# Feed-forward: the last chained product of a tile issued in the next tile's turn, with another order of refills and unpacking

## The edit

The products of a tile come in the order 0, 1, then product 6 of the tile before, then 2, 3, 4, 5; the bank of products 4 and 5 is exchanged (4 to `B`, 5 to `X`), so that two products stand between all links. `b1` gets two buffers, and the second gate writes into `hb` directly. The low parts of weight pieces 5 and 6 are made in the tile's own turn, and so the load of the weights after next waits for the middle of a turn. GpSimd normalises first, then makes the sums of the weights, then those of h, and those of x one pair of tiles later; two of the seven refills get their low part on GpSimd. The transposes come after product 5 and no longer after product 3. The refills are loaded earlier. For the down-projection the first four tiles of v are loaded and unpacked one tile earlier, each tile of v from the fifth on gets a buffer of its own for its scales (`sc2`), shifting and scaling are a stage apart, and the low parts of v are made one stage later.

```diff
-    A11, S1, S2, A12, S3, S4, A22 = range(7)
+    A11, S1, S2, A12, S4, S3, A22 = range(7)
...
+    order = []
+    for u in range(LAST):
+        order += [(u, 0), (u, 1)] + ([(u - 1, 6)] if u else []) + [(u, p) for p in (2, 3, 4, 5)]
+    order += [(LAST, 0), (LAST, 1), (LAST - 1, 6), (LAST, 2), (LAST, 3)]
...
-    REFILL = [S2, S3, S4, A11, S1, A22, A12]
+    REFILL = [S2, S4, S3, A11, S1, A12, A22]
...
+    LOW_BY = "VGVVVVG"
...
             def load_v_scale(tile, j):
-                if tile:
+                if 0 < tile < 4:
                     sp.wait_ge(s["v_scaled"], tile)
+                buffer = sc2[0 if tile < 4 else j]
...
# sync engine, turn of a tile
+                    if hf == 1 and LAST - 4 <= u < LAST:
...
+                        load_v(u - LAST + 4, u - LAST + 4)
+                        load_v_scale(u - LAST + 4, u - LAST + 4)
+                    if hf == 0 and u == LAST - 1:
+                        load_refill(0)
+                        load_refill(1)
                     if u < LAST - 1 or hf == 0:
                         sp.wait_ge(s["w_lo"], n_w(hf, u) + (3 if u == LAST else 7))
                         load_w((u + 2) % NT, e)
-                    if hf == 1 and u >= LAST - 3:
-                        load_v(u - LAST + 3, u - LAST + 3)
-                        load_v_scale(u - LAST + 3, u - LAST + 3)
...
# sync engine, down-projection
+                if c < 5 and hf == 0 and st == 1:
+                    sp.wait_ge(s["v_lo"], c * 7 + 7)
...
+                    for j in range(2 * width(c + 1)):
+                        load_v(4 * c + 4 + j, j)
+                        load_v_scale(4 * c + 4 + j, j)
...
# GpSimd, turn of a tile
-                    if e == 0 and (m or hf):
-                        h_sums(hf if m else 0, m - 1 if m else PAIRS - 1)
-                    if after:
-                        w_sums(*after)
                     if prepared(hf, u) is not None and e:
                         normalise(prepared(hf, u))
                     if after:
+                        w_sums(*after)
+                    if e == 0 and (m or hf):
+                        h_sums(hf if m else 0, m - 1 if m else PAIRS - 1)
+                    if hf == 0 and e and m % 2 == 1 and 3 <= m <= 9:
+                        x_sums(4 + (m - 3) // 2, xr)
+                    if hf == 0 and u == LAST - 1:
+                        refill_low(1)
+                    if after:
                         w_last_sum(*after)
-                    if prepared(hf, u) is not None and e and m % 2 == 0:
-                        x_sums(3 + m // 2, xr)
+                    if hf == 0 and u == LAST:
+                        refill_low(6)
...
# ScalarE, turn of a tile (after)
+            def full(hf, u, turned):
...
+                nc.scalar.activation(a0[:, :], X[f % 2], ACT.Copy).then_inc(s["r1"], 1)
+                w_high(hf, u, 5)
+                act.wait_ge(s["mm"], n_mm(hf, u, 1))
...
+                nc.scalar.activation(b1[f % 2][:, :], B, ACT.Copy).then_inc(s["p5"], 1)
+                if turned is not None:
+                    copy_x(turned)
+                if u:
+                    second_gate(hf, u - 1)
+                w_high(hf, u, 6)
+                w_high(hf, u + 1, 0)
+                act.wait_ge(s["mm"], n_mm(hf, u, 2))
+                nc.scalar.activation(b0[:, :], X[f % 2], ACT.Copy).then_inc(s["r2"], 1)
...
+                w_high(hf, u + 1, 1)
+                w_high(hf, u + 1, 2)
...
# VectorE, turn of a tile (after)
+            def full(hf, u, ahead):
...
+                if u:
+                    second_sum(hf, u - 1)
+                unpack(hf, u + 1)
+                w_low(hf, u, 5)
+                if u:
+                    second_h(hf, u - 1)
+                w_low(hf, u, 6)
                 for p in range(3):
-                    w_low(*after, p)
+                    w_low(hf, u + 1, p)
...
# VectorE, down-projection
-                if c < 5 and hf == 0 and 2 <= st < 2 + 2 * width(c + 1):
-                    v_unpack(4 * c + 4 + st - 2)
-                if c < 5 and hf == 1:
-                    v_low(c + 1, st)
+                if c < 5 and hf == 0:
+                    for tile in range(4 * c + 4, 4 * c + 4 + 2 * width(c + 1)):
+                        if st == 2 + tile % 4:
+                            v_shift(tile)
+                        if st == 3 + tile % 4:
+                            v_scale(tile)
+                if c and hf == 0 and st == 0:
+                    v_low(c, 6)
+                if c < 5 and hf == 1 and st:
+                    v_low(c + 1, st - 1)
...
# TensorE
-                for u in range(LAST):
-                    full(hf, u, prepared(hf, u) if u % 2 else None)
-                last_tile(hf)
+                for u, p in order:
+                    if u < LAST:
+                        step(hf, u, p)
+                    else:
+                        last_step(hf, p)
+                    if p == 5 and u % 2 and prepared(hf, u) is not None:
+                        transpose(prepared(hf, u))
```

More of the change, by code:

```diff
@@ L979, in feed_forward_phase, with n_mm @@
     s = {n: sem("f_" + n) for n in names}
+    order = []
+    for u in range(LAST):
+        order += [(u, 0), (u, 1)] + ([(u - 1, 6)] if u else []) + [(u, p) for p in (2, 3, 4, 5)]
+    order += [(LAST, 0), (LAST, 1), (LAST - 1, 6), (LAST, 2), (LAST, 3)]
+    place_of = {which: n + 1 for n, which in enumerate(order)}
     def n_w(hf, u):
         return hf * 150 + u * 7
-    def n_mm(hf, u):
-        return hf * 151 + u * 7
+    def n_mm(hf, u, p):
+        return hf * len(order) + place_of[u, p]
     def n_full(hf, u):
@@ L1067, in load_v_scale @@
             def load_v_scale(tile, j):
-                if tile:
+                if 0 < tile < 4:
                     sp.wait_ge(s["v_scaled"], tile)
+                buffer = sc2[0 if tile < 4 else j]
                 for a in range(2):
                     half = slice(a * 64, a * 64 + 64)
-                    sp.dma_start(sc2[half, :], s2[tile * 2 + a:tile * 2 + a + 1, :].to_broadcast([64, D])).then_inc(
+                    sp.dma_start(buffer[half, :], s2[tile * 2 + a:tile * 2 + a + 1, :].to_broadcast([64, D])).then_inc(
                         s[f"v_in{j}"], 16)
             def load_acc(q):
-                sp.wait_ge(s["mm"], n_mm(1, LAST) + q + 1)
+                sp.wait_ge(s["mm"], n_mm(1, LAST, q))
                 sp.dma_start(acc[:, 4 * q:4 * q + 4, :], x2[4 * q:4 * q + 4, :, :].rearrange(
@@ L1083, in load_raw @@
                     sp.wait_ge(s["g_lo"], k - 1)
+                else:
+                    sp.wait_ge(s["mm"], n_mm(1, LAST - 1, 4))
                 if c == 5:
@@ L1136, in _ @@
             load_raw(4)
             store_h_rest(1, PAIRS - 1)
+            load_raw(5)
+            load_acc(2)
+            load_acc(3)
             for k, (c, hf, st) in enumerate(STAGES):
-                if k + 5 < len(STAGES):
+                if 1 <= k and k + 5 < len(STAGES):
                     load_raw(k + 5)
[L1141 to L1149, removed]
+                if c < 5 and hf == 0 and st == 1:
+                    sp.wait_ge(s["v_lo"], c * 7 + 7)
+                    if c == 0:
+                        sp.wait_ge(s["hb_a_out"], 32 * PAIRS)
+                        sp.wait_ge(s["hb_b_out"], 32 * PAIRS)
+                    for j in range(2 * width(c + 1)):
+                        load_v(4 * c + 4 + j, j)
+                        load_v_scale(4 * c + 4 + j, j)
@@ L1226, in w_last_sum, with refill_low @@
                                         ALU.subtract).then_inc(s["w_sums"], 1)
+            def refill_low(r):
+                p = REFILL[r]
+                pool.wait_ge(s["x_hi"], 28 + r + 1)
+                nc.gpsimd.tensor_tensor(xs_lo[p][:, :, :, :].rearrange("p i k n -> p (i k n)"),
+                                        refill[r % 2].rearrange("p i f -> p (i f)"),
+                                        xs_hi[p][:, :, :, :].rearrange("p i k n -> p (i k n)").bitcast(F32),
+                                        ALU.subtract).then_inc(s["x_lo_pool"], 1)
             def g_low(k):
@@ L1281, in _ @@
                     if after:
-                        w_last_sum(*after)
-                    if prepared(hf, u) is not None and e and m % 2 == 0:
-                        x_sums(3 + m // 2, xr)
-            for k in range(3):
-                g_low(k)
-            v_sums(0)
+                        w_sums(*after)
[6 more added lines that the diff above has]
+                    if after:
+                        w_last_sum(*after)
+                    if hf == 0 and u == LAST:
+                        refill_low(6)
+            v_two_sums(0)
+            v_third_sum(0)
+            g_low(0)
+            v_last_sum(0)
+            g_low(1)
+            g_low(2)
             h_sums(1, PAIRS - 1)
-            v_last_sum(0)
             for k, (c, hf, st) in enumerate(STAGES):
@@ L1292, in _ @@
                     g_low(k + 3)
```

(134 more changed lines are left out.)

200 lines of the change are left out of this document (98 added, 102 removed).

## The computation

```python
def dequant_q40(w, s, out_features, in_features):
    msb = w >> 4
    lsb = (w & 15 ^ 8) - 8
    g = jnp.concatenate([msb, lsb], axis=1).reshape(-1, GROUP)
    deq = g.astype(s.dtype) * s[:, None]
    return deq.reshape(out_features, in_features)
...
W1 = dequant_q40(w1, s1, hidden, dim)      # hidden 2752, dim 1024
W3 = dequant_q40(w3, s3, hidden, dim)
W2 = dequant_q40(w2, s2, dim, hidden)
a = jnp.einsum('bsd,hd->bsh', x, W1)
b = jnp.einsum('bsd,hd->bsh', x, W3)
h = jax.nn.silu(a) * b
return jnp.einsum('bsh,dh->bsd', h, W2)
...
x = x + _L0_ffn_ref(_layernorm(x, axis=-1), ...)
```

## The kernel as it stood

| What | us |
|---|---|
| Median of 3 runs | 3342.49 (3338.42 to 3346.09) |
| Profiled execution, its own time | 3337.16 |
| Its span in the trace | 3335.4 |
| TensorE matmul busy | 3012.3 (90% of the span) |
| VectorE busy | 1995.3 (60%) |
| ScalarE busy | 1252.9 (38%) |
| GpSimd busy | 1249.2 (37%) |

### Profiler output for the unedited kernel

One profiled execution on the slowest core, in us unless ns is written; L12 is line 12 of the kernel. 1 busy time (PEld: TensorE's weight loads), 2 busy tenths in 40 slices (PEclk: granted clock), 3 DMA queues, 4 the chain that ended last, 5 costly groups with the idle time before them and its releaser, 6 DMA issues. The chain is left out here.

```text
span 3335.4 us, 40679 instructions
## 1 busy us (share of the span) xinstructions
PE 3012.3 (90%) x14368; PEld 2280.0 (68%) x14368; DVE 1995.3 (60%) x3060; ACT 1252.9 (38%) x2721; POOL 1249.2 (37%) x923
## 2 busy tenths in 40 slices
PE   7999997799999999999995588888799999699998
PEld 6888886566666666666662477767677777577777
DVE  5311112566666666666664776666777777477677
ACT  2100000566665666666552432333333333222221
POOL 2100001233333333333333555555444444555563
PEclk9999998899999999999996799999899999799999
DMA  4222223011111111111102133323522224745544
GB/s 142 92 74 72 72 74 125 26 38 38 50 45 44 38 45 43 38 50 46 42 20 70 50 114 122 120 109 116 188 101 101 101 101 131 242 136 142 139 127 158
DMA packets 105473, 298.82 MB, mean 90 GB/s; under 512 B 11408, under 2 KB 17552, under 8 KB 99984
## 3 DMA queue, kind: packets, MB, share of 16 engines
q1 hardware_dynamic: 105360, 297.33, 26.7%
HBM read 207.64 MB, written 89.65 MB: 89 GB/s over the span
## 5 line engine op out<-in xcount | busy, mean ns | idle before, releaser
L920 PE MATMUL ff_banks<-xs_hi,ws_hi 128*128 128x512 f32 x1208 | 340.4, 405 | 89.3 <-ACT up_b L1362 56.7
L920 PE MATMUL ff_banks<-xs_lo,ws_hi 128*128 128x512 f32 x1208 | 338.3, 404 | 0.0
L920 PEld LDWEIGHTS ff_banks<-xs_hi,ws_hi 128*128 128x128 f32 x1208 | 232.1, 195 | 146.7 <-issue 63.9
L920 PE MATMUL ff_banks<-xs_hi,ws_lo 128*128 128x512 f32 x1208 | 329.2, 395 | 0.0
L283 DVE TENSOR_SCALAR qkv_out<-qkv_acc 128x512 f32<-128x512 f32 x96 | 66.4, 692 | 396.3 <-PE qkv_acc L313 396.3
L920 PEld LDWEIGHTS ff_banks<-xs_lo,ws_hi 128*128 128x128 f32 x1208 | 237.0, 196 | 51.5
L920 PEld LDWEIGHTS ff_banks<-xs_hi,ws_lo 128*128 128x128 f32 x1208 | 233.3, 193 | 50.2
L1232 POOL TENSOR_TENSOR g_lo<-g_raw,g_hi 128x1024 fp32r<-128x1024 f32 (+1 forms) x84 | 198.5, 2371 | 175.2 <-ACT g_hi L1398 175.2
L1349 ACT ACTIVATE ws_hi<-words 128x512 fp32r<-128x512 f32 x214 | 133.9, 628 | 303.9 <-PE ff_banks L920 179.4
L657 ACT ACTIVATE scores<-scores,neg_max 128x128 f32<-128x128 f32 x512 | 199.2, 390 | 120.2 <-DVE neg_max L488 120.2
L698 POOL TENSOR_TENSOR scores<-scores,row_rec 128x512 f32<-128x512 f32 x128 | 133.1, 1040 | 294.4 <-DVE row_rec L766 294.4
(11 more groups left out here) (203 smaller groups left out, 6313.8 us busy)
## 6 DMA issues: line engine op xcount, KB each, us to landing
words<-in_w SPq DMA_DIRECT2D x44, 1024.0 KB, 4.9
g_raw<-hc SPq DMA_DIRECT2D x70, 512.0 KB, 4.2
hc<-h_pair SPq DMA_DIRECT2D x22, 1280.0 KB, 4.4
qkv<-qkv_out SPq DMA_DIRECT2D x96, 256.0 KB, 2.0
qk_in<-qkv SPq DMA_DIRECT2D x16, 1024.0 KB, 5.0
w_stage<-in_w_attn SPq DMA_DIRECT2D x56, 256.0 KB, 3.1
hc<-h_pair SPq DMA_DIRECT2D x22, 512.0 KB, 2.7
words<-in_w SPq DMA_DIRECT2D x88, 128.0 KB, 3.8
```

Of the source, the lines that this page charges most:

```text
L920: last = nc.tensor.matmul(out, l, r, start=start and n == 0, stop=n == len(left) - 1, skip_group_check=not start)
```

## Forecast, written ahead of the run

TensorE was taken to bound the up-projection; gains of 52 + 23 + 25 + 4 + 8 + 12 = 124 us, with perhaps 6 more from the clock, gave 3,213 us, range 3,185 to 3,250 us.

## Measured

Change in run time: -4.7%.

| | before | after |
|---|---|---|
| Median, us | 3342.51 (4 runs) | 3187.68 (4 runs, 3182.42 to 3189.07) |
| Ratio, 95% interval | | 0.9534 (0.9518 to 0.9551) |
| Span of the profiled execution, us | 3335.4 | 3185.4 |
| Mean granted clock | 0.954 | 0.967 |

A forecast was written before the change was run, and what follows sets the result against it.

The forecast's parts named there:

- the 52 us of waits for a bank's copy and for normalised rows: Up-projection, first half: TensorE's waits of 31.2 us for the copy and 20.7 us for rows, nearly all expected to go.
- the clock gives 23 us: Up-projection, first half: TensorE's granted clock rises from 0.94 towards 0.99 over 466 us, worth 23 us.
- The copy comes in time because two products stand between the links: Up-projection: two products between links give the copy one product more, about 2.7 us; GpSimd also makes weights' sums first.
- The copy is late because GpSimd makes the weight piece behind its sums of h: Up-projection: ScalarE reaches the copy only after a weight piece GpSimd makes after its sums of h; 31.2 us of first-half waits.
- Normalising first ends the transposes' waits: Up-projection, first half: GpSimd normalises before both sums, transposes come two products later; nearly all 20.7 us of waits go.
- Another 25 us of the copy's waits from there on: From 2350 us on, another 25.5 us of waits for the bank's copy should go.
- The refill of x between the halves gives 4 us: Refill of x: 7.5 us of waiting for a weight piece should halve, giving 4 us.
- the turn to the down-projection 8 us: Turn to the down-projection: v loaded a tile earlier, first pieces before the gates; about 8 of 11.8 us go.
- The down-projection gives 12 of the 25.5 us of waits for its additions: Down-projection: a buffer for each scale stops VectorE waiting for loads and delaying additions; perhaps 12 of 25.5 us go.
- the clock 6 us more: Refill of x, turn and down-projection: the clock after these three may give 6 us more.
- VectorE, squeezed into a shorter tile, may take some back: Up-projection: VectorE's unpacking, squeezed into a shorter tile, may take back some of the gain; no size given.
- at worst each tile waits 3.5 us for its unpacking: Refilling weights only mid-turn makes each of 42 tiles wait 3.5 us, 147 us in all: about 3,360 us; slower, chance 0.03.

## Afterwards

### Why the prediction was right, and where it was short

The main cause of the 155 us is the order of GpSimd's work in the up-projection. With only that order put into the kernel before (normalise, then the weights' sums, then those of h) it took 3249.3 us, a ratio of 0.9717, about 97 us less. With only that order taken out of the kernel after it took 3276.8 us, 89 us more. The second product between the dependent products of a tile brought some 30 us: without it, and with VectorE's sum back in the tile's own turn, the kernel after took 3217.3 us. Buffers of their own for the scales brought 27 us of the down-projection: with them alone in the kernel before, that stage fell from 468.6 to 442.0 us.

- *In the first half the 52 us of waits for a bank's copy and for normalised rows go, and the clock gives 23 us.* Right: with one product counted that moved to the next stage the half fell by 75 us, its granted clock rose from 0.94 to 1.00, the busy time of its matmuls fell by 25 us, and of the waits only 1.6 us, for a sum, are left.
- *The copy comes in time because two products stand between the links, and because the weights' sums come first.* Both are true, but the prediction did not weigh them, and the second carried it. The exchange of weights' sums and sums of h alone, in the kernel before, took the second half from 411.9 to 386.0 us; the whole change took it to 382.3 us like for like (379.6 and the moved product of 2.7 us).
- *The copy is late because GpSimd makes the weight piece behind its sums of h.* This reason was the smaller part. In a turn of the second half the copy came 4.0 us later where GpSimd had sums of h to make. Of these 3.0 us lay in VectorE's unpacking, which took 6.8 us beside the sums of h and 3.7 us without them, and only the last 1.0 us in GpSimd's queue. One exchange removed both, so that the forecast came out although it had not counted the larger part of the delay: in this it was lucky. The Trainium skill, "SBUF — State Buffer", section "SBUF: two separate sides", says that VectorE and GpSimd contend for one pair of ports, which one of them holds for a whole instruction. The trace agrees in so far as both lengthen while they overlap: a scaling of 1.22 us takes 2.2 us, and a GpSimd sum, 1.29 us with VectorE idle, takes 2.15 us. It does not show either held up for the other's whole length, as each grows by only 0.9 to 1.0 us.
- *Normalising first ends the transposes' waits.* Right, and worth more than its 20.7 us: once the bank's copy was in time, the transposes came up earlier and waited 41.6 us. Normalising first then took 52 us off the first half. With the transposes behind product 5 and GpSimd's old order, in the kernel after, they did not wait either, but there TensorE lost time elsewhere, and so it is not shown that their new place would have been enough by itself.
- *Another 25 us of the copy's waits from there on.* About right: the second half gave 30 us. TensorE's idle time in it fell from 23.9 to 1.4 us, and the busy time of its matmuls by 7 us, with a granted clock of 0.98 before and 0.99 after.
- *The refill of x between the halves gives 4 us, the turn to the down-projection 8 us.* The refill gave 3 us, near the number but not by the path that was forecast: the wait for a weight piece fell from 7.5 to 2.1 us and one for the last tile's part of h from 5.3 to 1.0 us, while 4.9 us for a sum on VectorE came new. The turn gave 14 us like for like: the whole wait of 11.8 us for the first pieces of v went, where 8 us had been counted.
- *The down-projection gives 12 of the 25.5 us of waits for its additions, the clock 6 us more.* This term was mis-sized, and with the turn it is why the time ended at the low edge of the range. The down-projection fell by 27 us. TensorE's waits for the additions fell by 11.4 us, from 25.5 to 14.1 us, near the 12 forecast; it was the clock that was counted too low. The granted clock rose from 0.95 to 0.98, and the matmuls' busy time fell from 437.8 to 422.3 us, by 15.5 us where 6 had been allowed for three stages together. The waits went another way than was forecast: behind the first reload of v VectorE's stops for scales shrank from 63.7 to 4.4 us, and all 20.0 us of TensorE's waits for the additions there went; at that reload VectorE's stop grew from 12.8 to 23.5 us, and TensorE's wait from 5.5 to 14.1 us.
- *VectorE, squeezed into a shorter tile, may take some back; at worst each tile waits 3.5 us for its unpacking.* Neither came. The unpacking alone takes 3.7 us, a little more than that; it got shorter in every second turn, since GpSimd's sums of h no longer run beside it, and TensorE is busy for 379.0 of the 380 us of the second half.

What stays open: that the new 14.1 us come from the 2 MB loads issued just ahead is read from the order and the landing times; no run moved those loads alone. Two runs narrow it. In the kernel before with buffers for the scales, the same 24 loads came in a row, more than 30 us behind the large ones; the loads of v took a median of 4.9 us to land, VectorE stopped 5.9 us, and TensorE did not wait for the additions. In the kernel after with v's old loads, right behind the large ones, they took 14.5 us, and TensorE waited 21.9 us. So the row of loads alone does not bring the wait. The gains of the refill and of the turn were not tested by a run of their own.

### What to carry to other kernels

When a wait names a copy on one engine, follow that engine's queue back to the work that holds it up, and compare how long the same instruction takes with and without work beside it. Here it was a helper two engines away, which made something needed a turn later ahead of something needed now and slowed a third engine meanwhile; its order was worth three times as much as more distance between the dependent matmuls. Removing one such wait can bring out the next at the same place, as the transposes showed, so a single exchange is judged by the time of the stage and not by the wait that vanished. Waits of TensorE can also cost time at the lower clock, and then a term that counts only the waits is too small. In the first half before, with waits of up to 5.2 us and 52 us in all, TensorE's granted clock was 0.94; with GpSimd's new order in the kernel before, with waits of up to 1.7 us and 10 us in all, it was 1.00.

### What the runs showed of the hardware

The same unpacking of a tile on VectorE (one shift, two scalings) took 3.7 us alone and 6.8 us beside GpSimd's tensor sums. A GpSimd sum of 128x512 took 1.29 us with VectorE idle, 1.3 to 1.75 us beside other work of VectorE, and 2.15 us beside the unpacking. Loads of 128 KB issued within 20 us behind two loads of 2 MB took a median of 12.4 us to land, against 3.3 us where the large loads lay more than 30 us ahead, and 4.9 us where 24 loads in a row came that far behind them.
